# A hybrid transformer layer on eight cores: a rearranged first sublayer, and attention whose probabilities are transposed by DMA

### What does this kernel compute?

```
u:(16,2048,1024)
x = x + conv_gate(layernorm(x))          # first sublayer
x = x + bitlinear_ffn(layernorm(x))      # FFN 0
x = x + causal_attention(layernorm(x))   # one head of 1024
x = x + bitlinear_ffn(layernorm(x))      # FFN 1, same weights

conv_gate:  p = ln @ W_in + b_in                      # 1024 -> 3072
            q, k, v = split(causal_conv3(p))          # depthwise, 3 taps
            y = q * causal_conv4(k * v)               # depthwise, 4 taps
            return y @ W_out + b_out
bitlinear:  w_scale = mean(|W|);  Wq = clip(round(W / w_scale), -1, 1) * w_scale
            xq = 8-bit round of x, one scale per token;  return xq @ Wq.T + b
attention:  softmax(mask(q @ k.T) / 32) @ v
```

### What was edited?

- The normalized tiles of the first sublayer are transposed by TensorE into PSUM and evicted by VectorE (first sequence) or ScalarE (second). Ten are transposed before step 0, six inside it, 16 between the output tiles of the first sequence.
- In a step y of the step before comes ahead of v's taps; the inner convolution comes ahead of v's matmuls. The taps are split by q, k and v.
- The sums of |W| take two buffers and run two per step in steps 0 to 7 of the first sequence, then one per step up to step 7 of the second. The thresholds run one per step from step 10 on (22 in the steps). The output tiles hold no weight pass; the loads of the ternary W1 stand between the first stores of the second sequence's tiles, those of W_q and W_k start at its tile 8, and the cast of W_v moves into FFN 0.
- Attention: probabilities have two buffers and are transposed by one DMA per tile into the same buffer as before; scores(r+1) is issued ahead of probabilities(r) times v, and its row max ahead of the output of r. The exp comes ahead of both evictions of q.

```diff
-N_ONE_THR = 16
+N_ONE_THR = 14
...
-    absb = at(8 * K, "absb", [128, 2048], F32)
+    absb = at(0, "absb", [128, 2 * 2048], F32)
...
-    pb = at(136 * K, "pb", [128, S], BF16)
+    pb0 = at(150 * K, "pb0", [128, S], BF16)
+    pb1 = at(136 * K, "pb1", [128, S], BF16)
...
-            elif q == 0:
-                sync.wait_ge(s_xn, X + 1)
-                if X == 16:
-                    sync.wait_ge(s_amm, 48)
-                out, n, lo = xTa[:], S, t % NT * 128
...
+            buf = abl(n)[0]
+            if n >= 2:
+                sync.wait_ge(s_abs, n - 1 if n < 16 else n)
+            sync.dma_start(out=absb[:, buf * 2048:(buf + 1) * 2048], in_=w_part(n)).then_inc(s_abl[buf], 16)
...
+                for X in range(11, 16):
+                    load_x(X)
+                load_abs(0)
+                load_abs(1)
...
-                for n in range(17):
+                for n in range(2, 17):
                     load_abs(n)
                 thr_load(0)
+                load_abs(17)
...
+                for n in range(10, 16):
+                    load_abs(9 + n)
+                    thr_store(n - 10)
             else:
-                for n in range(16):
-                    if n % 2 == 0 and n < 14:
-                        load_abs(25 + n // 2)
-                    thr_store(n)
+                for n in range(16, 32):
+                    if n < 23:
+                        load_abs(9 + n)
+                    thr_store(n - 10)
...
-                if s == 0:
-                    transpose_x(16 + i)
                 store(16 * s + i)
-                if s == 0 and i % 2:
-                    load_abs(17 + i // 2)
...
-                if s == 1 and 3 <= i < 10:
-                    thr_store(13 + i)
+                if s == 1 and i in (0, 2, 4, 6):
+                    n = i // 2
+                    sync.wait_ge(s_ths[0], 32 * (n + 1))
+                    sync.wait_ge(s_ths[1], 32 * (n + 1))
+                    load_t1(0, n)
...
+                sync.wait_ge(s_exp, r + 1)
+                if r >= 2:
+                    sync.wait_ge(s_av, r - 1)
+                nk = (r % NT + 1) * 128
+                sync.dma_start(out=pT[:, r % 2 * S:r % 2 * S + nk].rearrange("p (c n) -> p c n", n=128),
+                               in_=(pb0, pb1)[r % 2][:, 0:nk], transpose=True).then_inc(s_pt[r % 2], 16)
+                if r:
+                    store(64 + r - 1)
...
-            else:
-                gpsimd.wait_ge(s_y, 64)
-                for p, wt in ((0, wqb), (1, wkb)):
-                    gpsimd.dma_start(out=wt[:].rearrange("p (c d) -> p c d", c=DC),
-                                     in_=wqk[p * D:(p + 1) * D, :].rearrange("(c p) d -> p c d", p=128),
-                                     ).then_inc(s_wqk, 16)
...
+                if s == 1 and i == 8:
+                    gpsimd.wait_ge(s_y, 64)
+                    for p, wt in ((0, wqb), (1, wkb)):
+                        gpsimd.dma_start(out=wt[:].rearrange("p (c d) -> p c d", c=DC),
+                                         in_=wqk[p * D:(p + 1) * D, :].rearrange("(c p) d -> p c d", p=128),
+                                         ).then_inc(s_wqk, 16)
...
+                if f == 0 and k == 2:
+                    gpsimd.dma_start(out=wv_s, in_=wv_t).then_inc(s_wvs, 16)
...
+        def t_evict(X):
+            vector.wait_ge(s_tx, X + 1)
+            vector.tensor_copy(xTa[:].rearrange("p (c n) -> p c n", c=DC)[:, :, X * 128:(X + 1) * 128],
+                               mb(("T", X)).rearrange("p (c n) -> p c n", c=DC)).then_inc(s_te, 1)
...
+        def taps(n, st):
...
+            p2 = p2b[:, st * S + h * 1024:st * S + (h + 1) * 1024]
+            vector.wait_ge(s_pr, 3 * n + st + 1)
+            t1, t0 = p1b[:, h * 1024:(h + 1) * 1024], p0b[:, h * 1024:(h + 1) * 1024]
...
+            if st:
+                t1, t0 = pkv[:, 0:1024], pkv[:, 1024:2048]
...
+                for k, out in ((1, t1), (0, t0)):
...
+                    own(vector.tensor_scalar(out, xkv[:, x0:x0 + 1024], sw_pp[:, 3 * c + k:3 * c + k + 1], None, OP.mult))
+                fence()
+            own(vector.tensor_tensor(p2, p2, t1, OP.add))
+            fence()
+            ins = vector.tensor_tensor(p2, p2, t0, OP.add)
+            if st:
+                ins.then_inc(s_u, 1)
+                vector.wait_ge(s_u, 2 * n + st)
+            else:
                 own(ins)
-                fence()
...
+        for X in range(16):
+            if X + 4 < 16:
+                stats(X + 4)
+            t_evict(X)
...
-                taps_q(n)
-                taps_kv(n)
+                taps(n, 0)
+                if n in (8, 24):
+                    asum_of(s)
+                taps(n, 1)
+                if n in (9, 25):
+                    scale_of(s)
                 if n % 16:
                     gate_y(n - 1)
-                if s:
-                    thr(n - 16)
+                taps(n, 2)
+                mul_kv(n)
+                if n >= 10:
+                    thr(n - 10)
...
+                if r < TT - 1:
+                    row_max(r + 1)
+                else:
                     h_max(1, 0)
-                for g in range((qi + 8) // 8):
-                    n = min(1024, (qi + 1) * 128 - g * 1024)
-                    vector.wait_ge(s_pt, p_base(r) + g + 1)
-                    if r >= 2:
-                        vector.wait_ge(s_av, r - 1)
-                    vector.tensor_copy(pT[:, par * S + g * 1024:par * S + g * 1024 + n],
-                                       mb(("P", p_base(r) + g))[:, 0:n]).then_inc(s_pe, 1)
-                if r < 28:
-                    v_evict(r + 1)
...
+                if r < TT - 1:
+                    v_evict(r + 1)
...
+            lo = X % NT * 128
+            scalar.copy(xTa[:].rearrange("p (c n) -> p c n", c=DC)[:, :, lo:lo + 128],
+                        mb(("T", X)).rearrange("p (c n) -> p c n", c=DC)).then_inc(s_te, 1)
...
-                    if st == 1 and s == 0:
-                        abs_sum(n)
-                    if st == 1 and s == 1 and n % 2 == 0:
-                        abs_sum(24 + n % 16 // 2)
+                    if n < 8 and st:
+                        abs_sum(2 * n + st - 1)
+                    elif 8 <= n < 24 and st == 1:
+                        abs_sum(n + 8)
...
+                scalar.wait_ge(s_neg, r + 1)
+                if r >= 2:
+                    scalar.wait_ge(s_pt[par], 16 * (r // 2))
+                    scalar.wait_ge(s_rinv, r - 1)
+                scalar.activation((pb0, pb1)[par][:, 0:nk], psm[:, 0:nk], AF.Exp, bias=mcol[:, 8 * par + 6:8 * par + 7],
+                                  scale=1.0 / 32.0, accum_out=cc[:, 2 + par:3 + par]).then_inc(s_exp, 1)
...
-                scalar.wait_ge(s_neg, r + 1)
...
-                    transposed(*range(16 * s + 8 * h + 4, 16 * s + 8 * h + 8))
+                    tensor.wait_ge(s_te, 16 * s + 8 * h + 8)
                 for st in range(3):
+                    if st == 2 and n == 9:
+                        w_scale(s)
+                    if st == 2 and n:
+                        inner(16 * s + n - 1)
                     p = 64 * s + 3 * n + st
...
-                if n:
-                    inner(16 * s + n - 1)
+                    if s == 0 and n == 0:
+                        trans(10 + 2 * st)
+                        trans(11 + 2 * st)
...
-                if i == 1:
-                    w_scale(s)
+                if s == 0:
+                    trans(16 + i)
...
+            scores(0)
             for r in range(TT):
                 s, qi, par = r // NT, r % NT, r % 2
-                scores(r)
...
-                if 28 <= r < TT - 1:
+                if r < TT - 1:
+                    scores(r + 1)
+                else:
+                    mm1(1, 0)
+                if r:
+                    tensor.wait_ge(s_res, 64 + r)
+                tensor.wait_ge(s_ve, 2 * r + 2)
+                tensor.wait_ge(s_pt[par], 16 * (r // 2 + 1))
+                for kt in range(qi + 1):
+                    for eh in range(2):
+                        mm = tensor.matmul(psm[:, av0(r) + eh * 512:av0(r) + (eh + 1) * 512],
+                                           pT[:, par * S + kt * 128:par * S + (kt + 1) * 128], v_at(16 * s + kt, eh),
+                                           start=(kt == 0), stop=(kt == qi))
+                mm.then_inc(s_av, 1)
+                if r < TT - 1:
                     proj_v(r + 1)
-                if r == TT - 1:
-                    mm1(1, 0)
```

More of the change, by code:

```diff
@@ L31, with abl @@
 XP = 16 + S
-N_ONE_THR = 16
+N_ONE_THR = 14
 def x_sem(X):
     return (X, 16) if X < 8 else (8 + X % 3, 16 * ((X - 8) // 3 + 1))
+def abl(n):
+    return (n % 2, n // 2 + 1) if n < 16 else (1, n - 7)
 def thl(n):
@@ L55, in dt_of @@
 def dt_of(X):
-    return X % 4, 16 * (X // 4 + 1)
+    return X % 4, 16 * (X // 4 - 7)
 def n_rb(O):
@@ L67, in s_base @@
     return sum((q % NT + 4) // 4 for q in range(r))
-def p_base(r):
```

(138 more changed lines are left out.)

60 lines of the change are left out of this document (10 added, 50 removed).

### Where does the old version spend its time?

One profiled execution on the slowest core, in us unless ns is written; L12 is line 12 of the kernel. 1 busy time (PEld: TensorE's weight loads), 2 busy tenths in 40 slices (PEclk: granted clock), 3 DMA queues, 4 the chain that ended last, 5 costly groups with the idle time before them and its releaser, 6 DMA issues.

```text
span 3316.4 us, 48465 instructions; the slowest of 8 cores (3289.4 to 3316.4 us)
## 1 busy us (share of the span) xinstructions
PE 2901.5 (87%) x17411; PEld 1713.5 (52%) x17510; DVE 2096.9 (63%) x2360; ACT 1061.8 (32%) x1589; POOL 423.0 (13%) x634
## 2 busy tenths in 40 slices
PE   1787558874679999999999899998979999999999
PEld 0333223331445766666676444444547666666765
DVE  3444327764677777777777454454477777777774
ACT  3556225640232333333232222221323333232321
POOL 2000330003200101010111210110011010111110
PEclk9999779997889999999999999999989999999999
DMA  8653795539642222122212743341332222222121
GB/s 182 158 110 92 217 259 146 155 124 271 205 163 79 77 58 77 58 71 65 71 61 61 215 132 99 98 138 50 110 102 77 58 74 62 71 62 73 55 61 39
DMA packets 218763, 359.38 MB, mean 108 GB/s; under 512 B 143840, under 2 KB 144096, under 8 KB 212064
## 3 DMA queue, kind: packets, MB, share of 16 engines
q1 hardware_dynamic: 211152, 328.49, 32.7%
q0 software_dynamic: 5792, 22.02, 4.1%
q10 hardware_dynamic: 1584, 5.77, 0.5%
HBM read 266.05 MB, written 79.69 MB: 104 GB/s over the span
## 4 chain that ended last, share of the span: by engine, by line
PE 65%; DVE 10%; ACT 8%; DMA 8%; issue 6%; POOL 2%; SPq 1%; DVEq 0%; ACTq 0%; POOLq 0%
PE psm L1389 25%; PE psm L1354 24%; PE psm L1522 4%; PE psm L1483 4%; PE mcf L1466 3%; ACT p2b L1137 3%; PE mcf L1457 2%; DMA xring<-x_in 2%; DMA rring<-x_in 2%; DVE p2b L771 2%; DVE hmx L931 2%; ACT xkv L1131 2%; PE psm L1309 1%; DMA absb<-w_t 1%; ACT absb L1113 1%
## 5 line engine op out<-in xcount | busy, mean ns | idle before, releaser
L1354 PE MATMUL psm<-xqT,t1b 128*128 128x256 bf16 x8192 | 905.1, 273 | 23.4 <-DMA xqT<-xbf 12.6
L1389 PE MATMUL psm<-t2b,hq 128*128 128x512 fp8e4 x4096 | 900.1, 379 | 1.5 <-DVE oring L885 1.5
L1175 ACT ACTIVATE hb<-psm,ppt,ws 128x256 f32<-128x256 f32 x1024 | 516.2, 560 | 1153.3 <-PE psm L1354 1116.2
L1354 PEld LDWEIGHTS psm<-xqT,t1b 128*128 128x128 fp8e4 x8192 | 803.9, 98 | 126.1 <-issue 24.7
L1389 PEld LDWEIGHTS psm<-t2b,hq 128*128 128x128 bf16 x4096 | 401.1, 98 | 466.2 <-issue 3.6
L931 DVE TENSOR_REDUCE hmx<-hb 128x256 f32<-128x2048 f32 (+2 forms) x160 | 465.7, 2911 | 255.0 <-ACT hb L1175 250.7
L1309 PE MATMUL psm<-xTa,winb 128*128 128x512 bf16 x1506 | 362.8, 401 | 142.4 <-ACT p2b L1137 80.0
L619 POOL TENSOR_TENSOR rring<-rring,brow 128x1024 f32<-128x1024 f32 x96 | 230.0, 2397 | 1449.3 <-DMA rring<-xc 722.0
L1309 PEld LDWEIGHTS psm<-xTa,winb 128*128 128x128 bf16 x1536 | 154.7, 102 | 349.8 <-issue 193.0
L912 DVE TENSOR_TENSOR hb<-hb,diag 128x4096 f32<-128x4096 f32 x64 | 283.0, 4422 | 3.7 <-DVE diag L906 0.5
L1322 PE MATMUL psm<-woutb,ybuf 128*128 128x512 bf16 x500 | 144.8, 452 | 133.5 <-DVE oring L858 104.4
(11 more groups left out here) (117 smaller groups left out, 2348.9 us busy)
## 6 DMA issues: line engine op xcount, KB each, us to landing
absb<-w_t SPq DMA_DIRECT2D x32, 1024.0 KB, 6.2
thr_w<-w_t SPq DMA_DIRECT2D x32, 1024.0 KB, 6.0
rring<-x_in SPq DMA_DIRECT2D x32, 512.0 KB, 7.2
xa<-oring SPq DMA_DIRECT2D x32, 512.0 KB, 6.3
xring<-xa SPq DMA_DIRECT2D x32, 512.0 KB, 3.7
rring<-xa SPq DMA_DIRECT2D x32, 512.0 KB, 4.3
xb<-oring SPq DMA_DIRECT2D x32, 512.0 KB, 3.0
xring<-xb SPq DMA_DIRECT2D x32, 512.0 KB, 3.6
```

Of the source, the lines that this page charges most:

```text
L1175: a = scalar.activation(hb[:, hc * 256:(hc + 1) * 256], bank[:, c * 256:(c + 1) * 256], AF.Gelu, bias=b1_pp[:, hc:hc + 1], scale=ws[:, 0:1])
L1354: mm = tensor.matmul(psm[:, o0:o0 + 256], t1b[:, dc * H + hc * 128:dc * H + (hc + 1) * 128], xqT[:, x0:x0 + 256], start=(dc == 0), stop=(d ...
L1389: mm = tensor.matmul(psm[:, o0 + eh * 512:o0 + (eh + 1) * 512], hq[:, (T % 4) * H + hc * 128:(T % 4) * H + (hc + 1) * 128], t2b[:, hc * D ...
```

### What were the times without the change?

| | us |
|---|---|
| median of 2 runs | 3358.49 (3316.93 to 3400.05) |
| the profiled execution | 3318.0 |
| its span (slowest core) | 3316.4; cores 3289.4 to 3316.4 |
| busy: TensorE, VectorE, ScalarE, GpSimd | 2901.5, 2096.9, 1061.8, 423.0 |
| first matmul of the first sublayer (L1309) starts | 51.4 |
| first output matmul (L1322) starts | 342.7 |
| second sequence's steps start, about (chain) | 481.7 |
| its output matmuls start, about (chain) | 730.2 |
| FFN 0 starts (L1354) | 870.2 |
| first score matmul (L1483) starts | 1871.4 |
| last score matmul starts | 2374.0 |

### What did the forecast say?

TensorE was taken to bound the steps once their loop is cut, and memory traffic the output tiles. Savings of 172 us, minus about 15, gave 157 off 3317: 3160 us, range 3090 to 3250.

### What happened to the run time?

The kernel now needs 5.5% less time.

The changed kernel takes 0.9445 times the time before, 95% interval 0.9433 to 0.9457: about 184 us less, from 3316 to 3132 us. Its median of 11 runs, 3176.14 us (3127.7 to 3592.46), holds runs in which one or both dies ran at a lower clock; the ratio leaves them out. The profiled execution took 3136.4 us, its span is 3134.8 us.

What follows compares the result with a forecast made beforehand.

Steps and rivals of the forecast that it cites:

- Steps: First sublayer's steps: y ahead of v's taps cuts the serial loop, TensorE's work then rules; 35 and 20 us saved.
- Start: Before the first matmul and in step 0: the loads stay, the DMA transposes go; 15 us saved.
- Output tiles: First sublayer's output tiles, both sequences: about 108 us each, held by traffic near 220 GB/s; 30 and 32 us saved.
- Weight passes: Moved from output tiles into steps: they ride on engines with room but take back part of the steps' saving.
- Attention: TensorE loses its transposes, 21.5 us, and their waits, 17.2 us; DMA transposes hide under scores; about 40 us saved.
- The give-back: About 15 us lost again to W_q and W_k coming late and the threshold in FFN 0.
- The strongest way to the other side: Late transposes stall TensorE 5 us an attention tile, weight traffic holds steps at 16 us: near 3340 us; slower 0.03.

### Why was the prediction right, and which terms were off?

The forecast was 3160 us (3090 to 3250); 3132 us was measured, 184 us saved where 157 were forecast. The parts of the change did gain, for the most part by the mechanisms named. Two steps of the reasoning failed: what bounds the output tiles, and what holds most steps once the loop is cut. By stretch, the start and the steps gave 105 us against a forecast 70, attention 50 against 40, the output tiles 36 against 62, and FFN 0 cost 9.5 against 15. That the errors had opposite signs brought the sum near, and that is luck.

- **Steps.** The forecast said that y behind all taps closes a serial loop through ScalarE and VectorE, 16.0 us a step in the first sequence and about 15 in the second, and that with y ahead of v's taps TensorE rules at 13.7 and 13.9 us, 55 us saved. This loop is the main cause of the outcome: the order, with the taps split for it, alone in the kernel before brought the chain to 12.1 us a step and the time down by 80 us (ratio 0.9752, 0.9723 to 0.9782), 86 us in the two stretches of steps; ScalarE's wait for y fell from 91.5 to 2.3 us in the first sequence with the whole change. The order undone alone in the changed kernel cost only 30 us, at 14.4 us a step, since there other work holds many steps anyway. In the steady steps 44 us were saved in the first sequence (16.4 to 13.3 us a step) where 35 were forecast, and 20 in the second (15.1 to 13.6) as forecast. The missing term is the beginning of the second sequence: from its first matmul to its first y 42.9 us passed before and 27.6 after, 15 us for which the forecast had nothing. That TensorE rules at last holds for part of the first sequence alone, 12.1 us a step at a granted clock of 1.00, where the stretch had 0.92 before; in the second VectorE, put "close behind" at 8.3 us and 3.6 for thresholds, works without a pause for 12.6 us a step.
- **Start.** The DMA transposes' removal was to save 15 us at the first matmul and in step 0. The first matmul came 6.5 us earlier and the first y another 19 us; with DMA transposes put back alone the first output tile came 16 to 19 us later and the kernel took about 20 us more.
- **Output tiles.** They were to fall to about 108 us each, held by 24 and 20 MB near 220 GB/s, 62 us saved. They fell to 122.5 and 113.0 us, 36 us saved. The step that failed is the bound. In the first sequence a loop between GpSimd's bias and small steps and VectorE's output and statistics takes 7.04 us a tile or 113 us for 16, with a load of x in it in each second tile of the changed kernel; with DMA transposes put back the stretch took 109.9 us at 249 GB/s, so 220 GB/s was no limit, and the transposes' engine didn't count. In the second sequence the chain still waits for residual loads, up to 14.3 us each, while 244 GB/s are moved. The sum itself was loose too: 20 MB at 220 GB/s are 91 us, not 108, and the first stretch was taken as 138 us where the trace has 131.9 from its first matmul to the next sequence's.
- **Weight passes.** Moving them, with some weight loads, out of the output tiles into the steps is worth about 39 us, by two kernels that both transpose by DMA in the first sublayer and differ by that and by attention: 57 us less in the output tiles, 4 more in the steps, 14 more in FFN 0. No kernel had this change alone.
- **Attention.** Forecast 40 us from TensorE's transposes and their waits; measured 49.7 us between the same two events of the traces. Of it 37 us remain with the old order of scores and DMA transposes. The waits for a DMA transpose are 1.1 us in all with the next scores first, and 14.8 us in five tiles with the old order. The order gains 12 us and would gain more: FFN 1's first matmuls now come 13 to 15 us before their weights, which the forecast didn't see. The order is no gain by itself: with TensorE transposing, scores first and VectorE's copies behind the next row max, attention took 48 us more than before the change, 17 of them that wait for weights, and the copies cost TensorE 64.9 us over 32 tiles.
- **The give-back.** 15 us were set for late W_q and W_k and one more threshold in FFN 0; 9.5 us came. The W_q and W_k loads weren't waited for: TensorE's waits there are 22.7 us for VectorE, busy with thresholds, ahead of K (17.0 before), and 16.4 us for the last output tile (9.7 before).

The strongest way to the other side, late DMA transposes and steps held at 16 us by weight traffic, did not come: a transpose of 16 blocks landed in 4.6 us, and the steps fell to 13.3 and 13.6 us on average with the weight passes in them. The Trainium skill, page "Advanced Engine Details and Errata", section "X-Bar Transpose (TRN2)", states that transpose DMAs are as fast as regular DMAs on this chip. The trace agrees: 4.6 us for a 512 KB transpose inside SBUF, beside medians of 2.9 to 4.9 us for 512 KB loads and stores of the later stages.

Taken one after another from the kernel before to the changed one, the differences are 80 us for the order of the step, 39 for the weight passes, 46 for attention and about 20 for TensorE's transposes, together 185 against 184. That they add up follows from the way they are taken and confirms no single share: the order of the step is worth 80 us when it comes first and 30 when it comes last.

### What carries over to other kernels?

Where the chain shows one instruction at a constant pitch longer than any engine's work in that time, look for a loop through program order, and move the one link that others wait for ahead of work that nobody waits for. Price the shorter step by every engine that then stands close behind, here VectorE with its thresholds. A latency that leaves an engine's queue (a DMA transpose) needs work of that engine between cause and use; the order that gives it that room was a loss here with the old mechanism, so the two are best tried together. Where an order brings matmuls forward, look whether the loads they need come forward too. When a DMA wait is taken out of a chain, add up what else stands in that loop before bandwidth is made the bound.

### What did the runs show of the hardware that wasn't expected?

- TensorE's granted clock, whose level 2.4 GHz is 1.00, was 0.92 from about 100 us to the end of the first sequence's steps at 78% busy before, and 0.98 at 94% busy after; where TensorE worked without a break (96 to 169 us) it was 1.00. It doesn't follow the busy share alone: in the second sequence's steps it was 0.96 both at 79% busy before and at 91% after.
- One DMA transpose of probabilities landed from 2.2 us (one block) to 4.6 us (16 blocks) after its issue, 3.5 us in the median; the one issued while W1 was loading took 14.0 us. The same transposes on TensorE were 21.5 us of work in 256 recorded instructions, with 17.2 us of waits before them in the old order; with the next scores first their copies were waited for 64.9 us.
- Equal code ran the first output stretch in 113.1 to 122.5 us on the eight cores of one execution. Where a load stood in the loop between engines for every second tile, its landing time, 5.9 to 7.6 us on the slowest core, counted; with the loads issued earlier all eight cores took 112.4 to 112.8 us.
